# Two graph-attention layers over an 8192 x 8192 adjacency: layer 0 turns its adjacency tiles on PE, keeps fp8 masks and sweeps one head at a time

### What does this kernel compute?

```python
def L0(h, adj, W1, b1, W2, b2, W3, b3, a):             # 2 heads of 64
    s1 = einsum('nhc,hc->nh', (h @ W1.T + b1).reshape(n, 2, 64), a[:, :64])
    s2 = einsum('nhc,hc->nh', (h @ W2.T + b2).reshape(n, 2, 64), a[:, 64:])
    e = leaky_relu(s1[:, None, :] + s2[None, :, :], 0.2)
    e = where(adj[:, :, None] == 1, e, -9e15)
    return einsum('ijh,jhc->ihc', softmax(e, axis=1), (h @ W3.T + b3).reshape(n, 2, 64))
x = x + L0(relu(layernorm(x)), adj, ...)               # x: 8192 x 128 f32, adj: 8192 x 8192 int32
x = x + L1(relu(layernorm(x)), adj, ...)               # the same with 8 heads of 16, + h, elu
```

### What does the change do?

Layer 0's adjacency is loaded as fp8. PE turns it by matmuls against a bf16 identity into PSUM banks 6 and 7 (two blocks, a "pair", at a time), ACT copies the pair into a ring of 96 blocks, and the ring feeds both the masks and the store to DRAM. The turning of a chunk runs one chunk ahead. A sweep takes one head of one chunk; its four accumulators are taken in turn from six banks. Plus masks start half on ACT and half on DVE; AND with the adjacency gives plus and XOR gives minus, on int32 views of fp8. DVE sums the three parts while it copies out. The loops are written out.

```diff
-GJ0 = 2            -S0 = 2            -AHEAD0 = 1
+GJ0 = 4            +NAT_SLOTS = 3     +RING = 96     +ACT_BLOCKS0 = 2     +T_LAG = 3
-        nat = [r.take(bf16, IB, JP * P) for _ in range(S0)]
-        adjT = [r.take(bf16, JP, CH) for _ in range(S0)]
-        mplus = [[r.take(bf16, GJ0, CH) for _ in range(H0)] for _ in range(SLOTS)]   # mminus alike
-        small = [r.take(fp8, JP, CH) for _ in range(2)]
+        nat = [r.take(fp8, IB, JP * P) for _ in range(NAT_SLOTS)]
+        ring = r.take(fp8, RING, CH)
+        plus0 = [r.take(fp8, GJ0, CH) for _ in range(SLOTS)]                         # minus0 alike
+        NG0 = NB // GJ0          # 16 groups a sweep; SWEEPS0 = NCH * H0 = 32; PAIRS = NB // 2 = 32 a chunk
+        def turned_early(G):     # the pairs that PE turns in group G, and ACT copies T_LAG groups later
+            sweep, g = G // NG0, G % NG0
+            if sweep == 0: return [2 * g + 4] if 2 * g + 4 < PAIRS else []
+            if sweep == 1: return [PAIRS + 2 * g]
+            pair = (sweep // H0 + 1) * PAIRS + sweep % H0 * NG0 + g
+            return [pair] if pair < NCH * PAIRS else []
+        # turned_late: in sweeps 0 and 1 a second pair, 2 * g + 5 and PAIRS + 2 * g + 1
+        def side0(G):                                                                # ACT
+            if G >= SLOTS:
+                act.wait_ge(masks_free0, G - SLOTS + 1)
+            for j in range(ACT_BLOCKS0):
+                last = nc.scalar.activation(plus0[G % SLOTS][:, j, :], s1bc0[sweep % 2], ACT.Sigmoid, scale=STEEP, ...)
+        def turned_out(u):                                                           # ACT
+            act.wait_ge(t_in_psum, u + 1)
+            ...
+            nc.scalar.copy(ring[:, slot:slot + 2, :].rearrange("p j n -> p (j n)"), psum[:, 6 * 512:8 * 512],
+                           saturate=False).then_inc(t_copied, 1)
+        def masks0(G):                                                               # DVE
+            ...
+            for j in range(ACT_BLOCKS0, GJ0):
+                last = nc.vector.tensor_scalar(plus0[G % SLOTS][:, j, :], s1bc0[sweep % 2], -STEEP,
+                                               steep_s2[:, g * GJ0 + j, h:h + 1], ALU.mult, ALU.is_le, saturate=False)
+            ...
+            nc.vector.tensor_tensor(plus, plus, m0, ALU.bitwise_and).then_inc(plus_ready0, 1)     # i32 views
+            dve.wait_ge(plus_ready0, G + 1)
+            nc.vector.tensor_tensor(minus, plus, m0, ALU.bitwise_xor).then_inc(minus_ready0, 1)
+        def copy_out0(sweep):                          # DVE, after the masks of group 1 of the next sweep
+            for i in range(IB):
+                ps = bank[(sweep * IB + i) % 6]
+                nc.vector.tensor_reduce(stage0[:, i, h, :]..., ps[:, 0:2 * U0]..., axis=AX.X, op=ALU.add)
+        def turn(u):                                                                 # PE
+            if u >= 1:
+                pe.wait_ge(t_copied, u)
+            pe.wait_ge(nat_in[piece % NAT_SLOTS], 16 * (piece // NAT_SLOTS + 1))
+            for k in range(2):
+                for i in range(IB):
+                    last = nc.tensor.matmul(bank[6 + k][:, i * P:(i + 1) * P],
+                                            nat[piece % NAT_SLOTS][:, i, jb * P:(jb + 1) * P], ident16[:, :], ...)
+            last.then_inc(t_in_psum, 1)
+        for G in range(GROUPS0):                                                     # PE, 512 groups
+            pe.wait_ge(plus_ready0, G + 1)
+            pe.wait_ge(minus_ready0, G + 1)
+            for i in range(IB):
+                n = sweep * IB + i
+                if g == 0 and n >= 6:
+                    pe.wait_ge(bank_free0, n - 6 + 1)
+                for j in range(GJ0):
+                    for t, m in enumerate((plus0, minus0)):
+                        last = nc.tensor.matmul(bank[n % 6][:, t * U0:(t + 1) * U0],           # U0 = 195
+                                                m[G % SLOTS][:, j, i * P:(i + 1) * P], X0[:, b, h, t, :], ...)
+                if i == IB - 1: last.then_inc(masks_free0, 1)
+                if i == IB // 2 - 1:
+                    for u in turned_early(G): turn(u)
+            for u in turned_late(G): turn(u)
-                    sync.dma_start_transpose(adjT[s][:, :, i * P:(i + 1) * P], nat[s][:, i, :])
-                pool.dma_start(small[q % 2], adjT[s])                                # the shrink
+            def store(piece):                                                        # SP, from the ring
+            def load(piece):                                                         # POOL
+                pool.wait_ge(t_in_psum, (piece - NAT_SLOTS + 1) * PIECE_PAIRS)
+                nat_load(piece)
```

More of the change, by code:

```diff
@@ L35 @@
 JP = 8
-GJ0 = 2
+GJ0 = 4
 GJ1 = 4
 SLOTS = 4
-S0 = 2
-AHEAD0 = 1
+NAT_SLOTS = 3
+RING = 96
+ACT_BLOCKS0 = 2
+T_LAG = 3
 AHEAD = 2
@@ L55, in gat_kernel @@
     NW = N // CW
-    NG0 = NB // GJ0
     NG1 = NB // GJ1
@@ L148, in gat_kernel @@
         r = Region(0, WORK, work)
-        nat = [r.take(bf16, IB, JP * P) for _ in range(S0)]
-        adjT = [r.take(bf16, JP, CH) for _ in range(S0)]
-        mplus = [[r.take(bf16, GJ0, CH) for _ in range(H0)] for _ in range(SLOTS)]
-        mminus = [[r.take(bf16, GJ0, CH) for _ in range(H0)] for _ in range(SLOTS)]
-        small = [r.take(fp8, JP, CH) for _ in range(2)]
-        s1bc0 = r.take(f32, H0, CH)
-        stage0 = r.take(f32, IB, H0, 2 * PARTS * K0)
+        nat = [r.take(fp8, IB, JP * P) for _ in range(NAT_SLOTS)]
+        ring = r.take(fp8, RING, CH)
+        plus0 = [r.take(fp8, GJ0, CH) for _ in range(SLOTS)]
+        minus0 = [r.take(fp8, GJ0, CH) for _ in range(SLOTS)]
+        s1bc0 = [r.take(f32, CH) for _ in range(2)]
+        stage0 = r.take(f32, IB, H0, 2 * K0)
+        flag_last = r.take(f32, IB, H0)
         r = Region(0, WORK, work)
@@ L182, in gat_kernel @@
         fin_e = [r.take(f32, FB, D) for _ in range(FS)]
-        bank = [ctx.enter_context(nc.psum_tensor(f"bank{i}", [P, 512], f32)) for i in range(8)]
+        psum = ctx.enter_context(nc.psum_tensor("psum", [P, 8 * 512], f32))
+        bank = [psum[:, i * 512:(i + 1) * 512] for i in range(8)]
         def bc(ap, n):
@@ L494, in pro_act @@
                         weights_act(l)
+                    nc.scalar.copy(ident16[:, :], ident[:, :]).then_inc(ident16_ready, 1)
                 if g == 3:
@@ L625, in gat_kernel @@
         s1row0 = s1_rows[0].rearrange("h (c n) -> c h n", n=CH)
[L626 to L631, removed]
+        nat_in = [sem(f"nat_in{s}") for s in range(NAT_SLOTS)]
+        mask_stored = [sem(f"mask_stored{s}") for s in range(3)]
+        s1bc_in = [sem(f"s1bc_in{s}") for s in range(2)]
+        t_in_psum = sem("t_in_psum")
+        t_copied = sem("t_copied")
+        side_act0 = sem("side_act0")
+        side_dve0 = sem("side_dve0")
         plus_ready0 = sem("plus_ready0")
@@ L642, in gat_kernel @@
         X0 = Xt[:, 0:NB * H0 * 2 * PARTS * K0].rearrange("p (b h t k) -> p b h t k", h=H0, t=2, k=PARTS * K0)
+        NG0 = NB // GJ0
+        SWEEPS0 = NCH * H0
+        GROUPS0 = SWEEPS0 * NG0
+        PAIRS = NB // 2
+        PIECE_PAIRS = JP // 2
+        RING_PAIRS = RING // 2
+        U0 = PARTS * K0
         def at(c, per, k):
             return c * per + k
[L648 to L666, removed]
-                else:
-                    eng.wait_ge(masks_free0, at(c, NG0, NG0 + SLOTS))
-                copy(stage0[:, i, h, :], bank[4 * who + n][:, 0:2 * PARTS * K0]).then_inc(bank_free0[who], 1)
@@ L671, in main0_act @@
[L671 to L714, removed]
@@ L716, in main0_dve @@
-        def main0_dve():
[L717 to L731, removed]
@@ L733, in main0_pe @@
-        def main0_pe():
[L734 to L738, removed]
-                    for j in range(GJ0):
[L740 to L753, removed]
@@ L755, in main0_sync @@
-        def main0_sync():
-            def piece(c, q, first):
-                s = q % S0
-                wait_alone(sync, nat_in[s], at(c, 16 * NP // S0, 16 * (q // S0 + 1)))
-                if not (first and q < S0):
-                    wait_alone(sync, minus_ready0, at(c, 2 * NG0, 2 * (q - S0 + 1) * JP // GJ0))
-                    wait_alone(sync, shrunk[s], at(c, 16 * NP // S0, 16 * (q // S0)))
-                for i in range(IB):
-                    sync.dma_start_transpose(adjT[s][:, :, i * P:(i + 1) * P], nat[s][:, i, :]).then_inc(transposed[s], 16)
-            def store(c, q):
-                wait_alone(sync, shrunk[q % S0], at(c, 16 * NP // S0, 16 * (q // S0 + 1)))
-                sync.dma_start(adjT8[c, q], small[q % 2].rearrange("p j n -> p (j n)").bitcast(u8)).then_inc(mask_stored[q % 2], 16)
[L770 to L773, removed]
-            with sync.Fori(1, NCH) as c:
-                for q in range(NP):
-                    piece(c, q, False)
-                    if q < 2:
-                        store(c - 1, NP + q - 2)
```

(185 more changed lines are left out.)

42 lines of the change are left out of this document (27 added, 15 removed).

### What did one profiled run look like?

How to read it: one execution, slowest core, us unless ns; L and a number is a source line. 1 busy time by engine, 2 the same in 40 slices (tenths; PEclk the granted TensorE clock), 3 DMA queues, 4 the chain that set the end, 5 groups by cost and what they waited for, 6 DMA issues and landing times.

```text
span 5220.0 us, 159565 instructions
## 1 busy us (share of the span) xinstructions
PE 4093.7 (78%) x66018; PEld 3949.2 (76%) x66018; DVE 4349.2 (83%) x5383; ACT 3911.2 (75%) x4917; POOL 1542.5 (30%) x1663
## 2 busy tenths in 40 slices
PE   4577776777677777763989898988989898988894
PEld 2577776777667677752989898988889898888884
DVE  7566666676666666688999999999999999999997
ACT  4566666566566566655998898999998898988894
POOL 6133333333333333346121313132221313131221
PEclk7788889898899898886999999999999999999897
DMA  1999999999999999991333333333333333333336
GB/s 36 160 198 198 200 197 187 191 206 197 190 198 195 192 198 200 189 186 60 112 119 115 117 116 117 120 114 124 110 121 113 117 116 117 120 114 122 104 120 164
DMA packets 794190, 766.28 MB, mean 147 GB/s; under 512 B 555742, under 2 KB 614368, under 8 KB 793504
## 3 DMA queue, kind: packets, MB, share of 16 engines
q1 hardware_dynamic: 692696, 516.52, 41.9%
q0 software_dynamic: 90032, 213.67, 23.9%
q10 hardware_dynamic: 10786, 25.63, 1.5%
HBM read 604.38 MB, written 84.21 MB: 132 GB/s over the span
## 4 chain that ended last, share of the span: by engine, by line
DVE 29%; DMA 26%; SPq 13%; issue 11%; PE 10%; ACT 6%; POOL 4%; POOLq 1%; DVEq 1%; ACTq 0%
DMA work<-work 20%; DVE work L973 18%; SPq L764 12%; PE bank L1017 8%; DVE work L983 8%; ACT work L933 6%; DMA work<-s_rows 2%; DMA adjT<-work 2%; DMA x_dram<-x_in 1%; POOL work L381 1%; DVE work L436 1%; PE bank L573 1%; DVE Xt L440 1%; PE bank L747 0%; DMA work<-agg_dram 0%
## 5 line engine op out<-in xcount | busy, mean ns | idle before, releaser
L1017 PE MATMUL bank<-Xt,work 128*128 128x102 bf16 x49152 | 2393.6, 212 | 336.4 <-DVE work L983 265.6
L1017 PEld LDWEIGHTS bank<-Xt,work 128*128 128x128 fp8e4 x49152 | 2358.4, 99 | 371.7 <-issue 363.9
L933 ACT ACTIVATE work<-work,steep_s 128x1024 fp8e4<-128x1024 f32 x2240 | 2345.5, 1145 | 158.0 <-PE bank L1017 151.6
L747 PE MATMUL bank<-Xt,work 128*128 128x195 bf16 x16384 | 1597.3, 262 | 596.9 <-DVE work L714 592.7
L747 PEld LDWEIGHTS bank<-Xt,work 128*128 128x128 bf16 x16384 | 1520.9, 104 | 673.3 <-issue 644.9
L652 ACT ACTIVATE work<-work,steep_s 128x512 bf16<-128x512 f32 x2048 | 1310.1, 712 | 784.2 <-PE bank L747 707.6
L973 DVE TENSOR_SCALAR work<-work,thr 128x1024 fp8e4<-128x1024 f32 x1856 | 1436.3, 833 | 82.8 <-DMA work<-s_rows 80.0
L711 DVE TENSOR_TENSOR work<-work 128x1024 bf16<-128x1024 bf16 x1024 | 755.0, 777 | 692.2 <-DMA work<-work 679.4
L983 DVE TENSOR_TENSOR work<-work 128x1024 int32<-128x1024 int32 x1024 | 1239.8, 1251 | 8.4 <-ACT work L933 7.1
L714 DVE TENSOR_TENSOR work<-work 128x1024 bf16<-128x1024 bf16 x1024 | 752.8, 775 | 0.0
L1081 POOL TENSOR_TENSOR work<-work 128x816 f32<-128x816 f32 x32 | 87.8, 2744 | 1980.2 <-ACT work L945 1980.2
(11 more groups left out here) (106 smaller groups left out, 1384.3 us busy)
## 6 DMA issues: line engine op xcount, KB each, us to landing
work<-adjT SPq DMA_DIRECT2D x256, 1024.0 KB, 5.8
work<-in_adj POOLq DMA_DIRECT2D x128, 1024.0 KB, 10.2
work<-work POOLq DMA_DIRECT2D x128, 512.0 KB, 11.9
adjT<-work SPq DMA_DIRECT2D x128, 512.0 KB, 6.1
work<-s_rows SPq DMA_DIRECT2D x32, 512.0 KB, 3.9
work<-s_rows ACTq DMA_DIRECT2D x32, 512.0 KB, 6.4
work<-work SPq DMA_TRANSPOSE x512, 6.6
work<-s_rows ACTq DMA_DIRECT2D x32, 256.0 KB, 7.1
```

The source lines that it names most:

```text
L747: last = nc.tensor.matmul(bank[n][:, t * PARTS * K0:(t + 1) * PARTS * K0], m[k % SLOTS][h][:, j, i * P:(i + 1) * P], X0[:, b, h, t, :], st ...
L933: last = nc.scalar.activation(mask8[k % SLOTS][:, h, :, j, :], s1, ACT.Sigmoid, scale=STEEP, bias=steep_s2[:, k * GJ1 + j, w.h + h:w.h + h ...
L1017: last = nc.tensor.matmul(bank[i][:, n * M1:(n + 1) * M1], mask, X1[:, b, o:o + M1], start=b == 0 and n == 0, stop=b == NB - 1 and n == 2, ...
```

### How long did it take before?

| | |
|---|---|
| time, median of 3 runs | 5212.3 us (5207.23 to 5238.38) |
| span of the profiled execution | 5220.0 us |
| layer 0's matmuls (line 747), first and last | 256 of them between 160 and 200 us; none after 2320 us |
| 1000 to 1600 us, busy | PE 442.46, DVE 413.05, ACT 373.89, POOL 207.08 us of 600; granted clock 0.90; DMA full, 196 GB/s |
| 400 to 2200 us, share of the 16 DMA engines | queue of POOL's casting DMAs 56.8%; queue of the transposes and stores 55.0% |
| median time to landing there | loads of adjacency (107) 10.2 us; shrinks (107) 11.9; transposes (427) 6.6; mask stores (106) 6.2 |
| ACT line 652 (sides of layer 0) | 2048 of 128x512, 1310.1 us busy |
| 2500 to 4000 us (layer 1), busy | PE 1336.01, DVE 1453.45, ACT 1360.71 of 1500 us; granted clock 0.96 |

### What happened to the run time?

Run time went down by 9.7%.

| | before | after |
|---|---|---|
| time, median of 4 runs each | 5218.45 us (5207.23 to 5238.38) | 4719.15 us (4718.2 to 4721.2) |
| ratio, 95% interval | | 0.9028 [0.9001, 0.9055] |
| span of the profiled execution | 5220.0 us | 4716.5 us |
| layer 0's first matmul (after: a turning one), start of its last | 173.9 us, 2310.1 us | 164.0 us, 1809.2 us |
| start of layer 1's first masked matmul | 2477.7 us | 1971.1 us |

All of the gain lies in layer 0: its last matmul moves forward by 500.9 us, the span shrinks by 503.5.

The account below looks back on a forecast made before the run. PE was to bound layer 0: 1475 us masked matmuls, 245 turning, some 60 first chunk and 20 joints make 1800 instead of 2145 us. So 5212 - 345 = 4867; predicted 4865 us, range 4770 to 4980.

Parts of the forecast that it names:

- The mechanism predicted: Layer 0: DMA transposes and shrinking DMA leave the critical path, which passes to PE; ACT and DVE have room, layer 1 untouched.
- ACT was put at 1230 us: Layer 0, ACT's work: 1024 half-wide sides at 0.64 us and 512 PSUM copies at twice 0.58 us, about 1230 us.
- DVE was put at 1130: Layer 0, DVE's work: 1024 tests and 1024 integer operations at half layer 1's 0.78 and 1.21 us, 128 reductions: about 1130 us.
- Loads were to fit in under 80%: Layer 0, DMA engines: loads alone, with the unchanged 0.5 MB stores, should fit in under 80% of a shorter stage.
- 16384 masked matmuls: Layer 0, PE: matmuls of 195 columns, scaled from layer 1 to 93 ns, taken as 90 ns with few pauses: 1475 us.
- 4096 turning matmuls: Layer 0, PE: matmuls of 128 columns that turn the tiles, at 60 ns each, add 245 us.
- first chunk, waiting for loads and turning twice as much: Start of layer 0: a first chunk that waits for loads and turns two chunks adds some 60 us.
- joints between sweeps: Layer 0, PE: joints add 20 us to the stage.
- the sum for PE: Layer 0's stage on PE: 1475 us, 245, some 60 and 20 make 1800 us, in place of about 2145.
- The strongest way to the other side: Layer 0: PE and ACT wait for each other at one turning bank pair, 4.4 us a group, 5320 us; slower: 0.03.

### Why the time fell by 500 us, and by more than predicted

**The main cause.** The DMA transposes were what held layer 0. In the kernel before the DMA engines were at a share of 1.14 (full) and PE had waited 538 us, nearly all of it for masks made of turned tiles. With each transpose replaced by a plain copy of the same bytes, and every wait kept, the old kernel took 4862 us instead of 5224; with the turning moving next to nothing, 4770 instead of 5217. These two runs show that the transposes held the stage, not by which of their costs: a plain copy took the DMA engines less time (its queue at 30% of them instead of 55%), landed sooner (3.5 us instead of 6.6) and also took less issuing (0.60 us instead of 1.72 by the median, 211 us of the issuing queue's 1200 instead of 904). The change takes this traffic and the shrinking DMA away altogether, and PE, which had been idle a quarter of the time, turns the tiles in those gaps: busy 442 of 600 us before, 600 of 600 after. With seven of eight turning matmuls left out the new kernel takes 4545 instead of 4719 us and PE still never pauses between 1000 and 1600 us, so PE's stream is now the bound, and the turning costs close to its price of 8 x 56 ns a group.

**The mechanism predicted was right.** DMA off the chain, PE in its place, ACT and DVE with room, layer 1 untouched: all of it is in the trace of the kernel after. ACT was put at 1230 us (its terms, 1024 x 0.64 and 512 x 1.16, add up to 1249) and took 683 us for the sides and 518 for the copies, 1201. DVE was put at 1130 and took 479 + 358 + 365 + 72 = 1274, since an integer operation of half the size took 0.70 us, more than half of 1.21, and the half-wide test 0.47, more than half of 0.78; DVE wasn't the bound, so this cost nothing. Loads were to fit in under 80% of the DMA engines, and the whole stood at 0.66.

**The size was wrong: 345 us forecast, 500 measured**, outside the range of 4770 to 4980 us. The prediction put layer 0 at 1800 us; it took 1645. Term by term:

| term | predicted | measured |
|---|---|---|
| 16384 masked matmuls | 90 ns each, 1475 us | 85.1 ns (2.72 us for 32), 1395 us |
| 4096 turning matmuls | 60 ns each, 245 us | 56 ns (0.45 us for 8), 229 us |
| first chunk, waiting for loads and turning twice as much | 60 us | 21 us, with all else that isn't the matmuls at these prices |
| joints between sweeps | 20 us | under 1 us (0.3 us of waiting for copied-out banks) |

The step that failed is the sum for PE: it had the right terms and put each too high, the price of a matmul above all (80 of the 155 us). That price was read as busy time over count in stretches where PE paused: 97.5 ns in the kernel before, at a granted clock of 0.90 (the prediction has 0.89), and 93 ns scaled from layer 1, at 0.96. The prediction saw that PE would hardly pause and took off only 3 ns; without pauses the clock stood at 1.00 and a matmul took 85.1 ns. The trace of the kernel before shows what is in 97.5 ns. Between 200 and 2312 us 14189 of its 16128 matmuls started at the full clock and came 86.4 ns apart where nothing held them up; 1939 started at the other level, half of it, and came 162 ns apart. That makes 95.5 ns on average, and the ends of some 210 unbroken runs of matmuls, where the last one takes its whole 0.25 us, make the other 2 ns. That the masks are fp8 now and were bf16 has little part in it: with the turning moving next to nothing the old kernel, too, ran its bf16 masks at 85.9 ns where PE didn't pause (length, busy us and matmuls, clock, DMA share, GB/s):

```profile
1410.00:1427.00 17.00, 17.00 (x198) 1.00 0.82 169
```

The 80 us alone would have left 4787 us, inside the range. The margins for the first chunk and the joints, taken from no row and 39 and 19 us too high, and 16 us of turning took the time out of it. The first chunk waited little: between 200 and 400 us PE was busy for 198 us. At the joints two spare banks let the next sweep begin before the last one was copied out, but they don't do it alone: with the same six banks, two mask slots instead of four and ACT's copies one group behind instead of three, PE waited 49.5 us for copying out in place of 0.3.

**The strongest way to the other side didn't come.** It had PE and ACT wait for each other at the single pair of turning banks, with 4.4 us a group. The group took 3.17: between two turnings of a pair there are 2.72 us of masked matmuls, and ACT begins its copy 0.65 us after the turn begins and needs 1.01 us, so that the banks are free 1.5 us before PE wants them. (512 groups of 4.4 us alone give the 5320 us that were named; with the 80 us for the first chunk and the joints it would have been 5400.)

**What the other parts did.** They kept the rest of the engines under PE. With AND and XOR on integers put back to fp8 arithmetic the new kernel took 6026 us, DVE being busy 97% of the time: with such masks the change would have been a loss of 800 us. With two mask slots and copies of turned pairs one group behind it took 4806 us, 87 more. What the new masks and sweeps, the missing shrink and loads of half the bytes bring by themselves is open: the old masks and sweeps with the turning moving next to nothing still kept PE waiting 206 us, but DVE, which makes the masks, had itself waited 209 us there for DMA transfers.

### What carries over to other kernels?

Where DMA transposes hold a stage and PE has gaps, turning tiles on PE can pay, though it isn't free: here it added 229 us to PE's stream, and the stage still took 500 us less. Price it by the stage's next bound, here PE's own stream of turning and main matmuls, and check that the engine that empties PSUM has room. When a change is to leave PE without pauses, price its matmuls at the full clock from a dense stretch of the timeline (here 32 matmuls in 2.72 us), not by busy time over count in a stretch with gaps. Combine 0/1 masks in fp8 on DVE as bit operations on int32 views rather than by fp8 arithmetic: a quarter of the elements for the same bytes, 0.70 us against 2.3.

### What did the runs show of the hardware?

- In these runs the granted clock went with PE's pauses and not with how full the DMA engines were. It was 1.00 with no pauses; 1.00 in the kernel after between 200 and 220 us, with PE busy for 19.7 of 20 us and the DMA engines at 1.03; 1.00 with one pause of at most 2.3 us per 50 us or so; 0.88 with a pause of up to 3.1 us in nearly every group and the DMA engines at 0.36; 0.90 in the kernel before, with 180 pauses of up to 10.5 us and the DMA engines full. What lies in between was not measured. These shares are means of two levels, full and half: matmuls of 195 columns came 86.4 ns apart at the one and 162 at the other.
- fp8 elements had no packed rate on DVE: 2048 in 2.30 us, 0.89 a nanosecond, against 1024 bf16 in 0.78 us, 1.3 a nanosecond. By the Trainium skill (VectorE: DVE Perf Modes, Mode 4×_2P) trn2's DVE doesn't pack fp8 on the path of its fastest mode. The product and the difference of two tensors, which the same section keeps off that path, weren't packed here either.
- A DMA transpose of 256 KB within SBUF landed in 6.6 us, a plain copy of the same 256 KB with rows of 2 KB in 3.5 us, beside the same loads, shrinks and stores. Issuing one took 1.72 us of its queue by the median and up to 12.5, issuing a plain copy 0.60 and up to 2.1.
- In the old kernel with plain copies POOL's first multiplication of a normalisation (390 elements) took 4.5 us instead of 0.87 on average: the median hardly moved (0.90 after 0.85 us), but single ones took up to 13.1. Why is open.
